# Two graph-attention layers on eight cores: plain float32 products for split float32r ones, layer 1 with features on partitions and normalised before its product, its source columns spread by DRAM transfers

## What was changed

- The split into high and low parts is gone: weights are loaded straight into the tile with the folded columns, and each projection product is one plain float32 product.
- `out_1` computes features by nodes: `xl1` is the stationary operand, the turned scores move, 2 products of 256 columns in place of 4 of 129.
- Layer 1's scores are exponentiated before the transpose, with the row sum taken by ScalarE's accumulator; VectorE takes the reciprocal and scales the rows; the transposed, normalised scores are copied out by ScalarE (8) or VectorE (8).
- ELU works on features by nodes straight from the bank of `out_1`; `turn_h2` is gone.
- The source columns of layer 1 are written to DRAM and read back broadcast to 128 partitions; `spread_1` is not called.
- The loads have another order (all of x early, `w1T` last), most of the warm-up products (`keep_busy`) after the first ten are gone, GpSimd has less to do, and the order of all engines is new.

```diff
+TURNS_BY_VECTOR = {(0, 1), (0, 2), (0, 3), (1, 0), (1, 2), (2, 0), (2, 3), (3, 1)}
+BY_DRAM = (0, 1, 2, 3, )
...
             def project(dst, n, g, t, columns):
...
-                pe.wait_ge(hT_hi_ready[n][g], 1)
+                pe.wait_ge(hT_ready[n][g], 1)
                 for c in range(KC):
-                    pe.matmul(dst, x_hi[:, c, rows], hi[:, c, columns], start=(c == 0), stop=False)
-                    pe.matmul(dst, x_hi[:, c, rows], lo[:, c, columns], start=False, stop=False)
-                pe.wait_ge(hT_lo_ready[n], count(g))
-                for c in range(KC):
-                    last = pe.matmul(dst, x_lo[:, c, rows], hi[:, c, columns], start=False, stop=(c == KC - 1))
+                    last = pe.matmul(dst, hT[n][g % 2][:, c, t * P:(t + 1) * P], w[n][:, c, columns], start=(c == 0), stop=(c == KC - 1))
...
             def out_1(g, hd, b, *before):
...
-                for t in range(T):
-                    for st in range(T):
-                        last = pe.matmul(bank[b][:, t * (F + 1):(t + 1) * (F + 1)], pT[:, st * NN + t * P:st * NN + (t + 1) * P],
-                                         xl1[g % XL1_SLOTS][:, st, hd, :], start=(st == 0), stop=(st == T - 1))
+                for st in range(T):
+                    last = pe.matmul(bank[b][:, 0:NN], xl1[g % XL1_SLOTS][:, st, hd, :], pT[:, st * NN:(st + 1) * NN],
+                                     start=(st == 0), stop=(st == T - 1))
...
+            def spread_by_dram(g):
+                sp.wait_ge(cols1_ready, count(g, T))
+                sp.dma_start(columns[g].rearrange("h t p -> p (h t)"), cols1[g][:, 0].rearrange("p h t -> p (h t)"), allow_slow_non_contiguous=True).then_inc(columns_out[g], 16)
+                sp.wait_ge(columns_out[g], 16)
+                if g >= 2:
+                    sp.wait_ge(y1_ready, count(g - 2, H * T))
+                sp.dma_start(src1[g % 2][:].rearrange("q h n -> q (h n)"), columns[g].rearrange("h t p -> (h t p)").unsqueeze(0)
+                             .broadcast_to([P, H * T * P])).then_inc(src1_in[g], 16)
...
-            def exp_1(g, hd, b):
...
-                act.activation(p1T[slot(g, hd, P1T_SLOTS)][:], bank[b][:], ACT.Exp).then_inc(p1T_ready, 1)
+            def exp_1(g, hd):
+                y = y1[slot(g, hd, Y1_SLOTS)]
+                for t in range(T):
+                    act.wait_ge(s1_ready, count(g * H + hd, T, t + 1))
+                    act.activation(y[:, t, :], y[:, t, :], ACT.Exp, bias=shift1[g][:, hd, t:t + 1], scale=-1.0,
+                                   accum_out=den1[g][:, hd, t:t + 1]).then_inc(p1_ready, 1)
...
+            def elu_exp(g, hd, b):
...
+                act.activation(e1[slot(g, hd, E_SLOTS)][:], bank[b][:, 0:NN], ACT.Exp, bias=b1_c[:, hd:hd + 1]).then_inc(e1_ready, 1)
...
-            def norm_1(g, hd, b):
...
+            def recip_1(g, hd):
+                dve.wait_ge(p1_ready, count(g * H + hd, T))
+                dve.reciprocal(rden1[g][:, hd, :], den1[g][:, hd, :]).then_inc(rden1_ready, 1)
+
+            def scale_1(g, hd):
+                y = y1[slot(g, hd, Y1_SLOTS)]
                 hold(dve, rden1_ready, count(g, H, hd + 1), held_dve)
                 for t in range(T):
...
+                    last = dve.tensor_scalar(y[:, t, :], y[:, t, :], rden1[g][:, hd, t:t + 1], None, ALU.mult)
+                last.then_inc(scaled_1, 1)
+
+            def clamp(g, hd):
+                dve.wait_ge(e1_ready, count(g, H, hd + 1))
+                e = e1[slot(g, hd, E_SLOTS)]
+                dve.tensor_scalar(e[:], e[:], 1.0, -1.0, ALU.min, ALU.add).then_inc(clamped, 1)
+
+            def elu(g, hd, b):
...
+                dve.scalar_tensor_tensor(out=h2T[g % 2][:, hd, :], in0=bank[b][:, 0:NN], scalar=b1_c[:, hd:hd + 1],
+                                         in1=e1[slot(g, hd, E_SLOTS)][:], op0=ALU.add, op1=ALU.max).then_inc(h2T_ready, 1)
...
+        def p1T_out(eng, g, hd, b):
...
+            copy(eng, p1T[slot(g, hd, P1T_SLOTS)][:], bank[b][:]).then_inc(p1T_ready(g, hd)[0], 1)
```

More of the change, by code:

```diff
@@ L23, with gat_kernel @@
 BANK_COLUMNS = 512
-SHIFTS_ON_POOL = set()
+TURNS_BY_VECTOR = {(0, 1), (0, 2), (0, 3), (1, 0), (1, 2), (2, 0), (2, 3), (3, 1)}
+BY_DRAM = (0, 1, 2, 3, )
 def count(g, each=1, part=None):
     return g * each + (each if part is None else part)
-def gat_kernel(nc, x, adj, w0, w0T, w1, w1T, w2, w2T, vectors, b1, b2, out):
+def gat_kernel(nc, x, adj, w0, w0T, w1, w1T, w2, w2T, vectors, b2, columns, out):
     G, _, T, D = x.shape
@@ L63, in gat_kernel @@
                vec[:, 2 * (KC + H):2 * (2 * KC + H)].rearrange("p (c s) -> p c s", s=2)]
[L64 to L67, removed]
+        b1_c = vec[:, 2 * (2 * KC + H):]
         b2_bc = sb("b2_bc", [P, D])
@@ L93, in gat_kernel @@
         pos = copies(2, "pos", [P, T, D])
-        xl1 = copies(XL1_SLOTS := 3, "xl1_", [P, T, H, F + 1])
-        h2T_hi, h2T_lo = copies(2, "h2T_hi", [P, H, NN], F32R), copies(2, "h2T_lo", [P, H, NN], F32R)
+        xl1 = copies(XL1_SLOTS := 3, "xl1_", [P, T, H, F])
+        h2T = copies(2, "h2T", [P, H, NN])
         xl2 = copies(2, "xl2_", [P, T, 2 + D + 1])
@@ L127, in gat_kernel @@
         hT_ps = [sem(f"h{n}T_ps") for n in range(2)]
-        hT_hi_ready = [each_graph(f"h{n}T_hi_ready") for n in range(2)]
-        hT_lo_ready = [sem(f"h{n}T_lo_ready") for n in range(2)]
+        hT_ready = [each_graph(f"h{n}T_ready") for n in range(2)]
         wh_ps, cols0_ready, bc0_ps, y0_ready, s0_ready = (sem(n) for n in ("wh_ps", "cols0_ready", "bc0_ps", "y0_ready", "s0_ready"))
@@ L155, in relu, with p1T_ready @@
             return eng.activation(dst, src, ACT.Relu) if eng is nc.scalar else eng.tensor_scalar(dst, src, 0.0, None, ALU.max)
[L157 to L161, removed]
+        def p1T_ready(g, hd):
+            by_dve = (g, hd) in TURNS_BY_VECTOR
+            before = sum(((i, j) in TURNS_BY_VECTOR) == by_dve for i in range(G) for j in range(H) if (i, j) <= (g, hd))
+            return (p1T_by_dve if by_dve else p1T_by_act), before
         def w_columns(i):
             return slice(0, D) if i == 0 else slice(extra[i], None)
[L169 to L180, removed]
         def far_of(eng, g):
@@ L235, in xl1_rows @@
                 eng.wait_ge(o1_ps, count(g - XL1_SLOTS, H))
-            dst, scale = xl1[g % XL1_SLOTS][:, t, heads, 0:F], rstd[1][g][:, t:t + 1]
+            dst, scale = xl1[g % XL1_SLOTS][:, t, heads, :], rstd[1][g][:, t:t + 1]
             src = src.rearrange("p (h f) -> p h f", f=F)
@@ L252, in xl1b_out @@
             xl1_rows(eng, g, t, slice(2, 4), bank[b][:, t * HALF:(t + 1) * HALF], xl1b_ready)
[L254 to L257, removed]
-            for t in range(T):
[L259 to L275, removed]
+        def p1T_out(eng, g, hd, b):
+            before = ago(g, hd, P1T_SLOTS)
+            if before:
+                eng.wait_ge(o1_ps, count(before[0], H, before[1] + 1))
+            eng.wait_ge(p1T_ps, count(g, H, hd + 1))
+            copy(eng, p1T[slot(g, hd, P1T_SLOTS)][:], bank[b][:]).then_inc(p1T_ready(g, hd)[0], 1)
         def xl2_out(eng, g, t, b):
@@ L302, in _ @@
         def _(sp):
[L303 to L313, removed]
@@ L327, in _ @@
[L327 to L341, removed]
+            load_x0(sp, 0)
+            load_x0(sp, 1)
+            load_vec(sp)
+            load_wT(sp, 0)
+            load_x(sp, 1)
+            load_w(sp, 0)
@@ new lines, in _ @@
+            load_x(sp, 2)
+            load_x(sp, 3)
+            load_b2(sp)
+            load_adj(sp, 0)
+            load_adj(sp, 1)
+            load_w(sp, 1)
+            load_adj(sp, 3)
+            load_wT(sp, 2)
+            load_adj(sp, 2)
+            load_w(sp, 2)
+            load_wT(sp, 1)
+            def spread_by_dram(g):
[6 more added lines that the diff above has]
+                             .broadcast_to([P, H * T * P])).then_inc(src1_in[g], 16)
@@ L342, in _ @@
+            for g in sorted(BY_DRAM):
+                spread_by_dram(g)
             for g in range(G):
@@ L357, in more_constants @@
             def more_constants():
-                pool.wait_ge(const_step, 4)
+                pool.wait_ge(const_step, 3)
                 pool.affine_select(out=no_self[:], in_=no_self[:], compare_op=ALU.not_equal, fill=0.0, base=0,
                                    pattern=[[-1, P]], channel_multiplier=1).then_inc(fixed_ready, 1)
-                for rows in (*xl1, ):
-                    pool.memset(rows[:, :, :, F:F + 1], 1.0).then_inc(fixed_ready, 1)
-                for rows in (*xl2, ):
+                for rows in xl2:
                     pool.memset(rows[:, :, 2 + D:], 1.0).then_inc(fixed_ready, 1)
@@ L435, in elu_exp @@
-            def elu_exp(g, hd):
-                before = ago(g, hd, U_SLOTS)
-                if before:
-                    act.wait_ge(h2T_ps, count(before[0], 2, before[1] // 2 + 1))
-                act.wait_ge(u_ready, count(g, H, hd + 1))
```

(332 more changed lines are left out.)

601 lines of the change are left out of this document (134 added, 467 removed).

## The program it belongs to

```python
# x: (32, 256, 256) float32; adj: (32, 256, 256) int32, about 0.8% ones
h = maximum(layernorm(x), 0)                  # layer 0, one head
Wh = h @ W0;  s_i, s_j = Wh @ a1, Wh @ a2
e = where(adj > 0, leaky(s_i[:, None] + s_j[None, :]), -9e15)
x = x + leaky(softmax(e, axis=1) @ Wh)
h = maximum(layernorm(x), 0)                  # layer 1: 4 heads of 128
mask = (adj > 0) | eye
xl = h @ W1;  asrc, adst = (xl * a_src).sum(-1), (xl * a_dst).sum(-1)
e = where(mask, leaky(asrc[:, None] + adst[None, :]), -1e9)
h = elu(softmax(e, axis=source).T @ xl + b1)  # 512 features
# layer 2: the same with W2, one head of 256, no ELU
x = x + (softmax(e2, axis=source).T @ (h @ W2) + b2)
```

## The kernel as it stood

| | before |
|---|---|
| median of 3 runs, us | 107.83 (107.6 to 108.42) |
| the profiled execution's own time, us | 107.17 |
| its span, slowest core, us | 105.1 (the page heads 104.8; 8 cores 103.0 to 105.1) |
| TensorE matmul busy | 95.7 us, 91% of the span, 687 instructions |
| VectorE busy | 82.7 us, 79%, 323 instructions |
| ScalarE busy | 63.7 us, 61%, 152 instructions |
| GpSimd busy | 31.9 us, 30%, 46 instructions |
| DMA | 5.12 MB read from HBM, 1.05 MB written |

### Profiler output for the unedited kernel

One profiled execution on the slowest core, in us unless ns is written; L12 is line 12 of the kernel. 1 busy time (PEld: TensorE's weight loads), 2 busy tenths in 40 slices (PEclk: granted clock), 3 DMA queues, 4 the chain that ended last, 5 costly groups with the idle time before them and its releaser, 6 DMA issues.

```text
span 104.8 us, 2278 instructions; the slowest of 8 cores (103.0 to 105.1 us)
## 1 busy us (share of the span) xinstructions
PE 95.7 (91%) x687; PEld 85.2 (81%) x687; DVE 82.7 (79%) x323; ACT 63.7 (61%) x152; POOL 31.9 (30%) x46
## 2 busy tenths in 40 slices
PE   6896999991898999999999999999999999998880
PEld 2265795990797989999999999989999999896660
DVE  0543697824969999999999899999999898765661
ACT  4020263662325999979899965699919585706420
POOL 5159689994990760540004300000000000000000
PEclk9999976999859999999999999999999999999999
DMA  2899999692000000000000000000011000110032
GB/s 56 158 237 322 316 324 295 31 159 66 0 0 0 0 0 3 6 0 3 0 0 9 0 0 0 0 0 9 0 50 50 6 3 0 50 50 0 0 102 101
DMA packets 3756, 6.31 MB, mean 60 GB/s; under 512 B 544, under 2 KB 1952, under 8 KB 3744
## 3 DMA queue, kind: packets, MB, share of 16 engines
q1 hardware_dynamic: 3744, 6.17, 22.6%
HBM read 5.12 MB, written 1.05 MB: 59 GB/s over the span
## 4 chain that ended last, share of the span: by engine, by line
PE 69%; DMA 15%; SPq 8%; DVE 3%; issue 2%; ACT 1%; DVEq 0%; ACTq 0%
PE bank L917 19%; DMA x_sb<-x 15%; PE bank L1030 14%; PE bank L1078 7%; PE bank L988 6%; PE bank L962 5%; PE bank L966 4%; PE bank L963 4%; PE bank L1055 3%; PE bank L1052 3%; PE bank L1051 3%; SPq L307 2%; SPq L313 2%; SPq L310 1%; SPq L304 1%
## 5 line engine op out<-in xcount | busy, mean ns | idle before, releaser
L1030 PE MATMUL bank<-xl,p1T 128*128 128x129 f32 x128 | 15.9, 275 | 0.0
L962 PE MATMUL bank<-w_hi,hT_hi 128*128 128x258 f32 (+2 forms) x48 | 14.8, 327 | 1.1 <-POOL w_lo L176 0.8
L1030 PEld LDWEIGHTS bank<-xl,p1T 128*128 128x128 f32 x128 | 15.2, 192 | 0.1
L963 PE MATMUL bank<-w_lo,hT_hi 128*128 128x258 f32 (+2 forms) x48 | 13.3, 296 | 0.0
L425 ACT ACTIVATE y<-bank,cols 128x256 f32<-128x256 f32 x32 | 13.0, 520 | 0.0
L615 DVE BATCH_NORM_STATS2 stats<-x_sb 128x6 f32<-128x256 f32 x16 | 6.1, 418 | 8.1 <-DMA x_sb<-x 8.1
L155 ACT ACTIVATE hT_hi<-bank 128x512 fp32r<-128x512 f32 x8 | 4.9, 615 | 12.3 <-PE bank L917 12.3
L917 PE MATMUL bank<-ident,y 128*128 128x128 f32 x80 | 11.4, 277 | 0.8 <-DVE y L287 0.8
L666 DVE CUSTOM_DVE_ANT_0 y<-y,far 128x256 f32<-128x256 f32 x32 | 11.8, 424 | 0.0
L962 PEld LDWEIGHTS bank<-w_hi,hT_hi 128*128 128x128 f32 x48 | 9.9, 206 | 2.0 <-POOL w_lo L176 1.3
L440 ACT ACTIVATE e<-u,neg_one 128x256 f32<-128x256 f32 x16 | 8.1, 530 | 4.5 <-DVE u L678 4.3
(11 more groups left out here) (80 smaller groups left out, 218.4 us busy)
## 6 DMA issues: line engine op xcount, KB each, us to landing
adj_sb<-adj SPq DMA_DIRECT2D x4, 256.0 KB, 8.9
w_raw<-w SPq DMA_DIRECT2D x2, 512.0 KB, 10.7
out<-x_sb SPq DMA_DIRECT2D x8, 128.0 KB, 1.7
x_sb<-x SPq DMA_DIRECT2D x3, 256.0 KB, 9.0
w1T_raw<-w1T SPq DMA_DIRECT2D x1, 512.0 KB, 7.1
w2T_raw<-w2T SPq DMA_DIRECT2D x1, 512.0 KB, 10.3
x_sb<-x SPq DMA_DIRECT2D x2, 128.0 KB, 2.4
w0T_raw<-w0T SPq DMA_DIRECT2D x1, 256.0 KB, 3.7
```

The lines of the kernel that those rows point to most:

```text
L962: pe.matmul(dst, x_hi[:, c, rows], hi[:, c, columns], start=(c == 0), stop=False)
L963: pe.matmul(dst, x_hi[:, c, rows], lo[:, c, columns], start=False, stop=False)
L1030: last = pe.matmul(bank[b][:, t * (F + 1):(t + 1) * (F + 1)], pT[:, st * NN + t * P:st * NN + (t + 1) * P], xl1[g % XL1_SLOTS][:, st, hd, ...
```

## On the chip

The edit cost 55.2% of the run time.

| | before | after |
|---|---|---|
| median, us | 107.93 (107.6 to 108.42, 4 runs) | 167.65 (167.51 to 170.34, 4 runs) |
| ratio after / before | | 1.552 (95% interval 1.545 to 1.560) |
| the profiled execution's own time, us | 107.17 | 167.57 |
| TensorE busy, us | 95.7 | 100.2 |
| VectorE busy, us | 82.7 | 80.1 |

What follows compares the result with a forecast made beforehand. TensorE was taken to bound the kernel, VectorE and ScalarE close behind. -1 us from TensorE's work, -3 start, -2 VectorE and tail, +2 ScalarE and trip: 107.8 - 4 = about 104 us, range 100.0 to 109.5.

Steps and rivals of the forecast that it cites:

- the trip through DRAM: Layer 1's source columns written to DRAM and read back: two transfers, estimated 5 us, exposed for the first graph at most.
- The strongest way to the other side: ScalarE, full in layer 1, and the DRAM trip keep TensorE waiting, some 6 us over forecast: 110 us; slower had 0.26.
- TensorE's price for one product: One plain float32 product of 257 columns takes 0.435 us, against 0.36 for the split triple; 80 triples add 6.0 us.
- its net of -1 us: TensorE's path: plain products add 6.0 us, 64 dropped transposes take off 7.0, `out_1` nearly unchanged; about -1 us.
- The start: Before 27 us, x loaded early and unsplit weights let about 3 us more of TensorE's work be done: -3 us.
- The -2 us for VectorE and the tail: VectorE trades low parts and score shift for copies, clamps and scaling; where it held TensorE, plus a thinner tail: -2 us.
- ScalarE's +7 us: ScalarE's work: layer 1's exponentials 22.9 us for 10.2, p1T copies 5.1, about 8 of evictions lost; about +7 us.
- the forecast that it comes up to TensorE's load in layer 1: Within layer 1, ScalarE's added work of about +7 us brings it to TensorE's load.
- the forecast 4: The whole kernel's expected gain, 107.8 - 4 = about 104 us; faster by over 1% had 0.62.

## Review

### Why the prediction was wrong

Forecast: 104.0 us (100.0 to 109.5), faster. Measured: 167.65 us against 107.93, ratio 1.552 (1.545 to 1.560). The main cause is the store of layer 1's source columns to DRAM in pieces of 4 bytes: 1,024 pieces for 4 KB in each graph. Written as 128 runs of 32 bytes, the same 4 KB in one store and read back by the same broadcast, the kernel takes 110.17 us; with the store and the read left out it takes 105.04.

- **The step that failed: the trip through DRAM.** The prediction gave the store and the broadcast read back 5 us together, exposed for the first graph at most. On core 2 the first two trips took 24.8 and 24.3 us, and all four graphs were exposed: ScalarE was idle before the leaky slope for 19.4, 18.6, 16.2 and 7.7 us, 61.9 in all, and the kernel lost 59.7. No row of the trace stood behind the 5 us, and the layout was not looked at. About 5 us is what the trip takes if it is written in 32-byte runs: 1.4 + 3.8 us. The diff said it in plain sight: the DRAM side is written as (p, h t) from an order (h, t, p), so no two neighbouring values of a partition lie together, and the call carries a flag that allows a slow, non-contiguous transfer. The Trainium skill, page "DMA: Bandwidth & Descriptors", section "Rules for kernel authors", says that a strided last dimension becomes one descriptor per element and should be rearranged to be contiguous; the trace agrees, with 1,040 packets under 512 B in the stretch of one write.
- **What the prediction had no thought of: the neighbour core.** With both cores of a pair writing 1,024 pieces, in the first two graphs the second write landed in 17 to 18 us instead of 8 to 9, and the first core's read of 512 KB, 3.8 us in the kernel with 32-byte runs, took 15.7 and 15.9. That it is the pieces and not the broadcast was shown by reading each partition's own row instead: still 12.2 us in the median on the core whose neighbour was writing and 4.7 us on the other, and 164.04 us in all. In that run two cores of one pair, once both had written, read in 4.4 and 5.3 us while, for most of that time, cores of the three other pairs still wrote, so the hindrance stays inside a pair. No kernel let one core write alone. The Trainium skill's "HBM Reference" says in its opening that a pair of cores shares its HBM; here cores 2 and 3 did hinder each other, but which shared part of the path it was, no run tells apart.
- **The strongest way to the other side** was named as ScalarE's fuller layer 1 together with the trip, 110 us. The direction was there, but the 6 us it allowed stand against 62.6 us for the trip alone (167.65 against 105.04 us with the trip left out), and it was joined to the wrong partner: the new exponential had 0.0 us of idle time before it.
- **TensorE's price for one product held; its net of -1 us was in truth about 0.** In a kernel that writes in 32-byte runs and lets ScalarE read without a step (105.36 us, columns in a permuted order), four plain products of 258 columns go from 55.42 to the next group at 57.16, 1.74 us, which is the 0.435 us forecast for one. TensorE's busy time there is 90.7 to 94.0 us by core against 92.7 to 95.7 before, but that fall is the warm-up products, 4.4 to 5.1 us now and 7.0 to 8.4 before. Without them, on cores whose clock stayed at 0.99 or above, it is 85.1 to 85.7 us (here and with the trip left out) against 85.4 to 85.7.

```profile
55.42 1.91 PE L972 MATMUL bank<-w_sb,h2T 128*128 128x258 f32 x8
57.16 1.47 PE L858 MATMUL bank<-ident,y 128*128 128x128 f32 x12
```

- **The start held.** TensorE, warm-up products left out, is busy for 18.5 to 20.2 us by core before 27.3 us in the same kernel, and for 12.8 to 14.1 in the kernel before; some of that is the same work taking longer at a lower clock. From 10 to 20 us the granted clock averages 0.86 over the eight cores (0.75 on the one shown) against 0.97 before; that the missing warm-up products lower it is not shown. **The -2 us for VectorE and the tail** can't be read apart. From 27.3 to 50 us TensorE has more gaps than before, not fewer: busy 20.84 of 22.7 us on the core shown against 22.43. The kernel before, core 5, then this one, core 4:

```profile
10.00:20.00 10.00, 8.36 (x65) 6.79 (x63) 7.28 (x30) 4.06 (x12) 8.59 (x6) 1.00 0.94 268
20.00:27.30 7.30, 4.36 (x31) 3.97 (x30) 3.28 (x13) 3.41 (x8) 5.08 (x6) 1.00 0.58 84
```

```profile
10.00:20.00 10.00, 9.76 (x43) 8.02 (x42) 6.71 (x29) 4.39 (x12) 4.44 (x6) 0.75 0.93 274
20.00:27.30 7.30, 7.30 (x47) 6.68 (x45) 5.45 (x21) 5.92 (x18) 3.14 (x5) 1.00 0.16 60
27.30:50.00 22.70, 20.84 (x101) 17.21 (x101) 18.96 (x70) 15.69 (x45) 7.93 (x11) 0.92 0.16 48
50.00:75.00 25.00, 24.49 (x136) 21.37 (x135) 23.82 (x99) 23.88 (x78) 0.00 (x0) 1.00 0.16 43
```

  (Columns: stretch, its length, busy us of TensorE, its weight loads, VectorE, ScalarE, GpSimd, clock, DMA share, GB/s.)
- **ScalarE's +7 us** was +2.6 (66.3 against 63.7 busy). The sum counted each accumulator read of 201 ns in full, 6 us for 32, but they cost next to nothing: in the changed kernel, on core 3, exponentials start at 57.80 and 58.29 us and the next activation at 58.78, one every 0.49 us, with the reads (from 58.20 and 58.69, 0.19 us each) lying across their ends. In the kernel of the last rows ScalarE is full all the same from 50 to 75 us, 23.88 of 25.0 us against TensorE's 24.49, so the forecast that it comes up to TensorE's load in layer 1 was right.

With the trip left out the kernel takes 105.04 us, with the trip in 32-byte runs and the unstepped read 105.36. Their ratios to the kernel before are 0.981 (0.968 to 0.994) and 0.974 (0.960 to 0.988), so everything but the trip gained 2 to 3 us, near the forecast 4.

### What to carry to other kernels

Before a transfer is priced by its bytes, count its pieces: look for the longest run that is contiguous on both sides, and treat a flag that permits a slow layout as a cost still to be measured. A small transfer that is repeated in a chain (store, wait, load, wait) can be exposed each time, as it was in all four graphs here, and the neighbour core paid as well. If a layout has to be turned somewhere, weigh the places: 4-byte pieces in DRAM cost 57.5 us more here than 32-byte runs; the step of 8 values in ScalarE's read that the runs brought with them cost 5 us; 8-byte pieces needed a step of only 2, next to nothing on ScalarE, but the kernel with them still took 126.9 us.

### What the runs showed of the hardware

- Time of a 4 KB store to DRAM by pieces: 128 pieces of 32 bytes 1.4 to 1.7 us in the median of a core; 512 of 8 bytes 2.9 to 3.6 us for a first write ahead of the neighbour's and 8.3 us in the median on a core whose neighbour also wrote; 1,024 of 4 bytes, on cores 2 and 3 in the first two graphs, 8.4 to 9.1 us on the core that began first and 17 to 18 us on its neighbour. In the third and fourth graph, where both wrote over most of the time, it was 11.0 to 21.5 us on either.
- A load of 512 KB from DRAM took 3.8 us with no small pieces about, 15.7 us while the neighbour's 1,024 pieces were in flight, and 5.7 us after the neighbour had written; 128 different rows of 4 KB cost no more than one row read 128 times.
- ScalarE's activation of 128 x 256 float32 from SBUF took 498 ns without a step, 525 with a step of 2 values and 769 with a step of 8. The Trainium skill, page "SBUF — State Buffer", section "Door 1: The DMA port swizzle", says that SBUF is read in lines of 16 bytes and that going over to a new line at each access costs; a step of 8 bytes that is nearly free and one of 32 bytes that costs 270 ns agree with it.
- TensorE's granted clock averaged 0.59 in the first hole (39.95 to 54.60 us) and 0.61 in the stretch of work right after it. What it took of the loss was not measured apart; TensorE is busy for 100.7 us in the mean of the eight cores, against 91.9 in the kernel that took 105.36 us, so by an estimate from these two the lower clock made its work some 9 us longer; how much of that lay beside the waits stays open.

```profile
39.95:54.60 14.65, 0.00 (x0) 0.00 (x0) 0.00 (x0) 0.02 (x1) 0.00 (x0) 0.59 0.42 36
54.60:65.50 10.90, 6.42 (x26) 5.37 (x27) 8.92 (x35) 8.15 (x25) 2.16 (x3) 0.61 0.05 1
```
